# Last batch of an attention block: attention product put directly behind q, residual on GpSimd put early, one tile of h put late

**Trace summary.** How to read it: one execution, slowest core, us unless ns; L and a number is a source line. 1 busy time by engine, 2 the same in 40 slices (tenths; PEclk the granted TensorE clock), 3 DMA queues, 4 the chain that set the end, 5 groups by cost and what they waited for, 6 DMA issues and landing times.

```text
span 808.6 us, 13671 instructions
## 1 busy us (share of the span) xinstructions
PE 783.3 (97%) x4761; PEld 406.6 (50%) x4761; DVE 715.2 (88%) x1392; ACT 493.6 (61%) x1168; POOL 399.4 (49%) x401
## 2 busy tenths in 40 slices
PE   6999898999999999999999999999999999999986
PEld 5445444454545545454555545455554545555452
DVE  5798999989898898989989898998889899898995
ACT  4478575675847566584746659474766847472651
POOL 1273955454535446453545546344554544354642
PEclk9999999999999999999999999999999999999999
DMA  8846857767668776756768676775868576483635
GB/s 316 287 83 127 183 100 183 139 143 167 121 163 158 169 150 146 163 115 177 147 167 156 159 142 131 168 146 161 152 170 142 138 160 135 118 157 92 123 61 157
DMA packets 292558, 122.72 MB, mean 152 GB/s; under 512 B 267820, under 2 KB 268536, under 8 KB 292488
## 3 DMA queue, kind: packets, MB, share of 16 engines
q1 hardware_dynamic: 292352, 121.74, 67.2%
q10 hardware_dynamic: 136, 0.10, 0.1%
HBM read 38.90 MB, written 16.84 MB: 69 GB/s over the span
## 4 chain that ended last, share of the span: by engine, by line
PE 82%; DVE 11%; ACT 3%; issue 2%; DMA 1%; POOL 1%; POOLq 0%; DVEq 0%; ACTq 0%; SPq 0%
PE bank L1213 78%; ACT q L602 1%; PE bank L1290 1%; DVE yhat L920 1%; DVE v_lo L905 1%; DVE y_stats L980 1%; DVE yhat L975 1%; PE bank L1245 1%; DMA hT<-xh_split 1%; DVE x_stats L722 1%; DVE yhat L913 1%; DVE kT L887 1%; PE bank L1238 0%; PE bank L1301 0%; DVE v L900 0%
## 5 line engine op out<-in xcount | busy, mean ns | idle before, releaser
L1213 PE MATMUL bank<-wo_hi,hT 128*128 128x512 f16 x512 | 156.3, 380 | 3.7 <-DMA hT<-xh_split 2.8
L1213 PE MATMUL bank<-wv_hi,xT 128*128 128x512 f16 x512 | 155.9, 381 | 3.4 <-DVE yhat L975 3.4
L1213 PE MATMUL bank<-wq_hi,xT 128*128 128x512 f16 x512 | 155.2, 379 | 0.6 <-DVE v L900 0.5
L582 ACT ACTIVATE kT<-kT,k_bias 128x512 f32<-128x512 f32 x64 | 45.6, 713 | 167.7 <-DVE k_bias L896 167.7
L415 POOL TENSOR_TENSOR kq_split<-kT,kq_split 128x512 f16<-128x512 f32 x64 | 81.1, 1275 | 131.7 <-ACT kq_split L589 131.5
L1213 PE MATMUL bank<-xT,wk_hi 128*128 128x512 f16 x480 | 143.3, 380 | 0.0
L602 ACT ACTIVATE q<-q,q_bias 128x64 f32<-128x64 f32 x512 | 128.7, 333 | 23.8 <-DVE q_bias L935 23.4
L419 POOL TENSOR_TENSOR kq_split<-q,kq_split 128x512 f16<-128x512 f32 x64 | 74.2, 1159 | 113.0 <-ACT kq_split L606 113.0
L411 POOL TENSOR_TENSOR xh_split<-h,xh_split 128x512 f16<-128x512 f32 x63 | 78.9, 1262 | 58.6 <-ACT xh_split L577 58.6
L1213 PE MATMUL bank<-wv_lo,xT 128*128 128x512 f16 x256 | 97.5, 381 | 0.0
L1213 PE MATMUL bank<-wo_lo,hT 128*128 128x512 f16 x256 | 97.3, 380 | 0.0
(11 more groups left out here) (180 smaller groups left out, 1501.6 us busy)
## 6 DMA issues: line engine op xcount, KB each, us to landing
xin<-in_x SPq DMA_DIRECT2D x15, 1024.0 KB, 5.4
out<-xin SPq DMA_DIRECT2D x15, 1024.0 KB, 5.0
mod_all<-mod_rows_scratch SPq DMA_DIRECT2D x16, 512.0 KB, 4.1
mask_raw<-in_mask_BxSx_fk SPq DMA_DIRECT2D x16, 256.0 KB, 5.6
xin<-in_L_cond_W_emb SPq DMA_DIRECT2D x2, 1024.0 KB, 14.4
xin<-in_x SPq DMA_DIRECT2D x4, 256.0 KB, 3.9
h<-in_L_cond_Wk SPq DMA_DIRECT2D x4, 256.0 KB, 5.8
q<-in_L_cond_Wv SPq DMA_DIRECT2D x1, 1024.0 KB, 8.2
```

The costliest lines, as they stand in the source:

```text
L582: nc.scalar.activation(kT[:, f, :], kT[:, f, :], ACT.Exp, bias=k_bias[:, f:f + 1], accum_out=k_sum[:, f:f + 1]).then_inc(kexp_ready, 1)
L1213: last = nc.tensor.matmul(dst, left, right, start=(n == 0), stop=(n == len(pairs) - 1))
```

**Starting point.**

- median of three runs: 808.98 us (808.13 to 809.22)
- the profiled execution, its own time: 810.41 us
- its span in the profile: 808.6 us
- granted TensorE clock, mean of the span: 0.994 of full speed
- TensorE (PE) busy: 783.3 us, 97%
- VectorE (DVE) busy: 715.2 us, 88%
- ScalarE (ACT) busy: 493.6 us, 61%
- GpSimd (POOL) busy: 399.4 us, 49%
- TensorE's share of the chain that ended last: 82%

**Task.**

```python
xn = _ln(x, ln_w, ln_b)
q = xn @ Wq + bq
k = xn @ Wk + bk + (1.0 - src_mask) * -1000000.0
q = jax.nn.softmax(q.reshape(b, t, h, dh), axis=-1)
k = jax.nn.softmax(k.reshape(b, t, h, dh), axis=1)
v = ((xn @ Wv + bv) * src_mask).reshape(b, t, h, dh)
att = jnp.einsum('bnhd,bnhl->bhdl', k, v)
y = jnp.einsum('bnhd,bhdl->bnhl', q, att).reshape(b, t, d)
emb_out = (jax.nn.silu(emb) @ W_emb + b_emb)[:, None, :]
scale, shift = jnp.split(emb_out, 2, axis=2)
hh = _ln(y, ln2_w, ln2_b) * (1.0 + scale) + shift
hh = jax.nn.silu(hh) @ W_out + b_out
return x + hh
```

**Modification.** Only the last batch is touched (the branches with `i == B - 1`, `more` false and `last`).

- TensorE: the attention product comes directly behind the four q products, and one output product of batch 14 after it (the order of the two is swapped). The two waits ahead of the output products of tiles 2 and 3 of batch 14 are gone.
- GpSimd: the four tiles of `residual` come ahead of the low halves of k, in place of lying between the low halves of q. The low half of tile 3 of h of batch 14 comes behind the low halves of q, and so do its high half on ScalarE and its transpose.
- ScalarE: the high half of q's tile 3 comes ahead of the high half of the attention, and the high half of h's tile 3 behind both.
- VectorE: silu of tile 3 comes three steps later, behind the sum of q's tile 0. `attention_out` comes ahead of the sum of q's tile 2, `q_inverse` ahead of `attention_low`, and the result of tile 0 of batch 14 goes into the tail, with those of tiles 1 to 3 behind the last low half of h.
- ScalarE's high halves of h of batch 15 wait for the transposes of batch 14.

```diff
@@ sync
-                    for t in range(NT):
+                    for t in range(NT if i + 1 < B else NT - 1):
                         turn_h(i - 1, t)
                     load_mod(i)
                 for t in range(NT):
                     turn_q(i, t)
+                if i == B - 1:
+                    turn_h(i - 1, NT - 1)
@@ gpsimd
                 if i > 1:
                     rstd_of_y(slice(0, NT), NT * i, i - 1)
+                if i == B - 1:
+                    residual(i)
                 if i > 1:
                     for f in range(NF):
                         k_low(i, f)
-                for t in range(NT):
+                for t in range(NT if i + 1 < B else NT - 1):
                     h_low(i - 1, t)
                 for t in range(NT):
-                    if i == B - 1 and t == 0:
-                        residual(i, (0, 1))
                     q_low(i, t)
                     if t == (NT - 1 if i == 1 else 0) and i + 2 < B:
                         rstd_of_x(i + 2)
-                    if i == B - 1 and t < 2:
-                        residual(i, (2 + t,))
                 if i < B - 1:
                     residual(i)
+                else:
+                    h_low(i - 1, NT - 1)
@@ scalar
+                if j == B - 1:
+
+                    act.wait_ge(h_turned[t], 16 * j)
                 act.wait_ge(h_ready, NT * j + t + 1)
                 nc.scalar.activation(h_split[:, t, HI], h[:, t, :], ACT.Copy).then_inc(hhi_ready, 1)
...
                     for t in range(NT):
-                        h_high(i - 1, t)
+                        if i + 1 < B or t + 1 < NT:
+                            h_high(i - 1, t)
                         v_high(i, t)
...
                 else:
-                    q_exp(i, 3)
+                    q_exp_high(i, 3)
                     att_high(i)
-                    q_high(i, 3)
+                    h_high(i - 1, 3)
@@ vector
                 v_out(i, 3)
-                silu(i - 1, 3)
+                if more:
+                    silu(i - 1, 3)
                 v_low(i, 2)
                 q_out_max(i, 0)
                 v_low(i, 3)
                 q_out_max(i, 1)
                 q_total(i, 0)
+                if not more:
+                    silu(i - 1, 3)
                 q_out_max(i, 2)
...
                 else:
+                    attention_out(i)
                     q_total(i, 2)
-                    result(i - 1, 0, LOW)
-                    attention_out(i)
                     q_total(i, 3)
+                    q_inverse(i)
                     attention_low(i)
-                    q_inverse(i)
...
             modulated(last, 3)
-            result(last - 1, 1, LOW)
+            result(last - 1, 0, LOW)
             silu(last, 2)
             silu(last, 3)
             dve.wait_ge(hhi_ready, NT * B)
             nc.vector.tensor_tensor(h_split[:, NT - 1, LO], h[:, NT - 1, :], h_split[:, NT - 1, HI], ALU.subtract).then_inc(lastlow_ready, 1)
-            result(last - 1, 2, LOW)
-            result(last - 1, 3, LOW)
+            for t in range(1, NT):
+                result(last - 1, t, LOW)
@@ tensor
                 for t in range(NT):
                     q_product(i, t)
+                attention_products(i)
                 if i < B - 1:
-                    attention_products(i)
                     for t in range(NT):
                         out_product(i - 1, t, LOW)
                 else:
 
                     out_product(i - 1, 0, LOW)
-                    attention_products(i)
...
                 if i == B - 1:
-                    pe.wait_ge(mod_ready, NT * i + 1)
                     out_product(i - 1, 2, LOW)
-                    pe.wait_ge(hlo_ready, NT * i + 1)
                     out_product(i - 1, 3, LOW)
```

**Estimate beforehand.** TensorE has no gap up to about 775 us, so only its 3.36 us gap before the last y and the tail count. 809.0 less 2.9 gives 806.1 us, range 804.8 to 808.2.

**Effect.** Change in run time: +0.47%.

The changed kernel took 812.82 us (median of 5 runs, 811.56 to 814.33) where the kernel before took 809.22 us (median of 5, 808.13 to 809.26) beside it: ratio 1.0047, 95% interval 1.0031 to 1.0063. It is slower, by 3.8 us by that ratio. Run once more on another occasion, with 12 runs of it and 23 of the kernel before, the ratio was 1.0022 (1.0011 to 1.0033), 1.8 us. Both exclude no change, and both exclude the forecast of 806.1 us.

What follows compares the result with a forecast made beforehand.

Steps and rivals of the forecast that it cites:

- 2.6 to 3.3 us earlier: Start of the last batch's first y product: claimed to come this much earlier, with 0.1 to 0.8 us of gap left.
- TensorE's work ends when it ended, and only the gap behind it counts: TensorE ahead of the last y: its work keeps its end near 775.3 us; only the 3.36 us gap can shrink.
- one output product would then run in the gap: TensorE, last batch: the output product that the attention product no longer waits behind was to run in the 3.36 us gap.
- The attention product ends one output product earlier: TensorE, last batch: the attention product was to end 2.7 us earlier, half of the 24 matmuls of 5.37 us.
- The softmax of q gets 2 to 3 us earlier: ScalarE's last exponentials: 1.20 us silu gone ahead of them and a shorter low half of v, together 2 to 3 us.
- A gap of 0.1 to 0.8 us would stay: TensorE ahead of the last batch's y: this much of the 3.36 us gap was to remain.
- The tail moves along unchanged: From the last batch's first y product on: same VectorE work, so the tail moves earlier with y by 2.6 to 3.3 us.
- The clock falls again ahead of the last batch's output products, and this is hidden: TensorE idles some 3 us there; if the clock falls for the first of four products, transposes of 3.19 us hide it.
- The way to the other side: Strongest counter-case: half clock reaches the final 24 matmuls, 3.3 us more; with some residual contention 810.0 us; chance of slower 0.04.
- Some contention from the early residual: GpSimd's residual moved earlier: named only within the counter-case of 810.0 us, without a size of its own.

**Why the prediction was wrong.**

**The main cause.** The change laid GpSimd's work on VectorE's, on the one operation that the first y product of the last batch waits for. The low half of the attention took 2.55 us in place of 0.86, with GpSimd making the low halves of q's tile 3 and h's tile 3 at the same time. Held apart by one wait, with every order as changed, it took 0.85 us and TensorE's gap fell from 5.5 to 3.8 us; with the old order of that step back the gap was 3.4 us, as before the change, and the time was 809.14 us, 0.9996 of the kernel before. So the step from the last exponentials to the first y product grew from 1.52 to 3.60 us: 1.7 us of it is the overlap (2.55 less 0.86), and the rest is the changed order, in the chain of waits the 0.35 us of `q_inverse`, which now stands ahead of the low half of the attention on VectorE.

The early residual took away what should have made up for this. With it alone put back the gap was 3.7 us and the ratio to the kernel before 1.0006; with residual and order both put back the gap was 1.6 us and the time 807.68 us, ratio 0.9979, faster than before. In the changed kernel y began 2.15 us later behind the end of TensorE's work (5.51 less 3.36), where 2.6 to 3.3 us earlier was forecast, and the tail behind it was 0.7 us longer.

**TensorE's work ends when it ended, and only the gap behind it counts.** The prediction's first step, and it held: behind 740 us TensorE was busy without a break up to the gap in every kernel that ran, and the variants differ in the gap and behind it. Its remark that one output product would then run in the gap does not fit this step: in the changed kernel that product ran from 770.99 us on and was over when the gap began, at 773.75.

**The attention product ends one output product earlier.** It did. VectorE took its result up at 772.96 us, 0.8 us ahead of the end of TensorE's work, where it had stood 0.9 us behind it. Nothing used it: ScalarE made the high half of the attention only at 776.20 us, behind the last exponentials, which stood ahead of it before too, and behind the high half of q, which the change put ahead of it.

**The softmax of q gets 2 to 3 us earlier.** This is the first step that failed. The last exponentials were over 1.91 us behind the end of TensorE's work, where it had been 1.84: nothing was gained. The prediction counted what leaves the stretch (a silu of 1.20 us, the residual under the low half of v) and gave the residual's new place no price. What leaves did count: that low half took 0.74 in place of 1.83 us, the first bias of q 0.17 in place of 1.07, and q's exponentials from first to last 9.8 in place of 11.2 us. But they began 1.5 us later against the end of TensorE's work (7.9 us ahead of it, not 9.4), which ate all of it. In the residual's new place GpSimd's 5.73 us lie under VectorE's modulation of y, whose pairs took 2.42 and 2.50 us in place of 1.41, and the bias of k came 3.5 us later against the end of TensorE's work; ScalarE passes that on to v and to q. With the residual alone put back the last exponentials were over 0.13 us behind TensorE's end, a gain of 1.7 us. So 1.7 of the forecast 2 to 3 us were to be had, but with the residual left where it was, and not by moving it. The late place of tile 3 of h, silu with it, is worth 0.7 us of it: with that tile alone put back it was 2.57 in place of 1.91 us.

**A gap of 0.1 to 0.8 us would stay.** The second failed step. It took the way from the last exponentials to y as unchanged, and never asked what follows the swapped high halves on GpSimd. ScalarE's order decides when GpSimd may start: with the high half of q ahead of that of the attention, GpSimd starts at 776.37 us and VectorE's operation at 776.73. In the kernel before that order kept the two apart by 0.1 us (the low half of the attention ended at 778.57, GpSimd began at 778.67).

**The tail moves along unchanged.** Nearly. It took 27.53 us in place of 26.79, and 0.6 us of that is the first y product, 1.48 in place of 0.86. The prediction called VectorE's work there the same, but one more result of batch 14 was put into it; it lay in the time in which the transposes are waited for and is not in the chain of waits. After a gap of 3.36 us TensorE still had full clock for the first y product, and half of it from about a microsecond later on; after 5.51 us the clock was already down when it began (us, busy and matmuls, granted clock, DMA share, GB/s):

```profile
778.00:779.00 1.00, 0.00 (x0) 0.94 0.20 41
779.00:780.00 1.00, 0.74 (x8) 0.50 1.10 205
```

**The clock falls again ahead of the last batch's output products, and this is hidden.** In the changed kernel it did not fall there: TensorE idled 2.56 us and the slices behind it show 1.00. With the order at the attention and the residual both put back the idle time was 3.35 us, and the clock did fall. There the tail was 27.67 us long, 0.9 us over that of before. The chain of waits lays this on the transposes of the last batch's tile 2, which took 4.03 in place of 3.19 us for a reason that stays open; the clock alone would have cost some 0.6 us by an estimate from the same trace. So that it is hidden is not borne out, and this would have been an error of 0.6 to 0.9 us in the sum, had the rest come true.

**The way to the other side** was named as the half clock reaching the final 24 matmuls, with a chance of 0.04 for slower. Those took 5.37 us, as before, and no row stood behind the 3.3 us that it gave them. "Some contention from the early residual" was in the same sentence, with no price of its own (its sum leaves 0.6 us for it), and not in the forecast; it took away the whole gain that was expected ahead of the last exponentials. The Trainium skill has a rule for this, in "SBUF — State Buffer", section "Who interferes with whom": a VectorE instruction with two inputs in SBUF contends with a GpSimd one that reads SBUF, and whichever comes second is blocked until the first is finished, while one with at most one SBUF input does not contend, as long as it does not run in a mode that uses both of VectorE's SBUF ports. The traces agree: in the changed kernel the first half of the attention's low half reads two SBUF tiles and ended at 777.79 us, 0.26 us behind GpSimd's operation, and y's normalisation, which reads a bank of PSUM and one small SBUF tile, kept its 0.69 us at 778.77 us, in the kernel where one wait holds GpSimd back, while GpSimd worked from 777.85 us on. That last clause of the rule matters here: the bias of q reads a single SBUF tile of 8 columns and was still held up under the residual (1.07 in place of 0.17 us in the kernel before); which mode it ran in no trace shows. The rule gives reason to ask about both collisions, that of the residual with the modulation of y and that at the attention; whether the instructions meet in time has to come from the trace.

**What stays open.** By gap and tail the traces give the change 2.9 us (33.04 less 30.15); the two timings gave 3.8 and 1.8 us. Runs of the kernel before alone spread from 808.0 to 811.9 us, and the traces show the point where TensorE's work ends at 772.9 to 775.3 us. From 400 us on TensorE has no idle time ahead of that point in any of the eight traces, so what makes it wander lies in the first 400 us, where nothing was changed; what it is stays open.

**What to carry to other kernels.**

Before moving work to an idle stretch of GpSimd, list the VectorE operations that lie there and what each reads: in its old place the residual stretched a low half of v (1.83 us) and a bias of q (1.07 us), in its new one it put the bias of k, on which ScalarE's exponentials of k and its work on v and q follow, 3.5 us back. And when two operations are swapped on one engine, follow what each releases on the others: the swap of two ScalarE operations of 0.6 and 0.8 us let GpSimd start just ahead of the one VectorE operation that everything waited for. A gap that ends with one small operation is worth a guard: one wait on GpSimd gave back 1.7 us of it.

**What was not expected of the hardware.**

An idle stretch of TensorE of 3.4 us and one of 5.5 us are not alike at the other end. After 3.36, 3.43, 3.72 and 3.81 us the clock was still full when matmuls began again and fell to 0.50 within about a microsecond; after 5.22, 5.50 and 5.51 us it had fallen before, and the first y product took 1.47 to 1.48 in place of 0.86 us (1.10 us after 3.72). After 1.64 us it did not fall at all. After 3.35 us ahead of the last output products it had also fallen already, so the length of the gap alone does not tell it.
